# A Mamba block and a routed feed-forward on one core: ScalarE scales the residual rows, TensorE adds them to the output product, and the end and the head run in another order

## The diff under test

In the middle, ScalarE gets a new piece `c1_xs`, which writes the rows of x times their scale into `rr`. `c1_wout` first adds `rr` to its bank by a matmul with the identity and then adds the output product; VectorE's `c1_rr` only takes the moments, from PSUM, and `c1_n` reads PSUM too. Some pieces stand behind other units in PLAN, the working banks are handed out by a fixed table, and the mask banks come free once ScalarE has copied them. In the head, the copies `diags` stand ahead of the first `dx` and no longer behind unit 2; the first norm comes ahead of other work, the first `ld` is split in two, `zx2` comes after `wx`, and `first_coef` between the two `dx`. At the end, `hm_1@5` and `hm_2@5` (GpSimd) and `w2a@5` and `w2b@5` (TensorE) move from LAST to TAIL, `c2_gb` of chunks 4 and 5 moves from GpSimd to VectorE's TAIL, and TAIL has another order, with `y14 y15` at TensorE's front. The last chunk keeps its own `t_rr` on VectorE.

```diff
                 ["zx1a", "c2_ohT"],
                 ["c1_wout"],
                 ["zx1b", "mask_0"],
-                ["zx2", "zx3", "mask_1"],
-                ["a_tr", "mask_2"],
-                ["wx"],
-                [],
+                ["zx2", "zx3"],
+                ["mask_1"],
+                ["wx", "mask_2"],
+                ["a_tr"],
                 ["w2a"],
                 ["w2b"],
                 ["ld", "c1_tr"],
...
             ],
             "act": [
                 ["w1_1"],
-                ["w1_2"],
+                ["w1_2", "c1_xs"],
                 ["zx0"],
                 ["c2_ohT", "c2_n4"],
                 [],
                 ["zx1", "mask_0", "a_norm"],
-                ["silu_x", "silu_z", "mask_1"],
-                ["a_xT", "mask_2", "c1_n"],
-                ["coef", "hi"],
-                [],
+                ["silu_x", "silu_z"],
+                ["mask_1", "c1_n"],
+                ["mask_2", "coef", "hi"],
+                ["a_xT"],
                 ["mid"],
                 ["c1_xf"],
                 ["c1_xfT", "dt_act"],
...
                 ["a_rstd"],
                 ["c2_out"],
                 ["c1_rs", "hm_0"],
-                ["hm_1"],
-                ["c1_x1"],
+                [],
+                ["c1_x1", "hm_1"],
                 ["rem1", "hm_2"],
                 ["c1_xrs"],
                 ["S"],
...
         }
...
         HEAD = {
-            "pe": """a_tr@0 out_and_x zx0a@0 zx0b@0 zx1a@0 zx1b@0 zx2@0 first_ld wx@0 first_b:0 first_b:1 zx3@0 a_tr@1""",
-            "act": """winT:0 first_norm a_xT@0 a_norm@1 first_silu:0 first_silu:1 dt_act@0 decays:0 hi@0 decays:1 mid@0 silu_z@0
+            "pe": """a_tr@0 out_and_x zx0a@0 zx0b@0 zx1a@0 zx1b@0 first_ld:0 first_ld:1 wx@0 zx2@0 first_b:0 first_b:1 zx3@0 a_tr@1""",
+            "act": """first_norm winT:0 a_xT@0 a_norm@1 first_silu:0 first_silu:1 dt_act@0 decays:0 hi@0 decays:1 mid@0 silu_z@0
                 a_xT@1""",
-            "dve": """a_stats@0 taps a_stats@1 first_norm winT:1 winT:2 x_copies negated sel out_copy first_dx first_coef""",
+            "dve": """a_stats@0 taps first_norm a_stats@1 winT:1 winT:2 x_copies negated sel out_copy diags first_dx:0 first_coef
+                first_dx:1""",
             "pool": "a_rstd@0 a_rstd@1 rem1@0 S@0",
             "sync": "c_store@0 c_load0@0 c_load1@0 c_load2@0",
         }
 
         LAST = {
             "pe": ["mix@5", "w1_2@4", "c2_o1@5 c2_ohT@4", "c1_wout@6", "mask_0@4 c2_score@5", "mask_1@4 mask_2@4", "w1_0@5",
-                   "w1_1@5 c2_ohT@5", "w1_2@5", "w2a@4", "w2b@4", "c1_tr@6 mask_0@5", "mask_1@5 mask_2@5", "skip@7", "w2a@5",
-                   "w2b@5"],
-            "act": ["w1_1@4", "c2_xm@5", "w1_2@4", "c2_ohT@4 c2_n4@3 c2_tanh@5", "", "mask_0@4", "mask_1@4 mask_2@4",
+                   "w1_1@5 c2_ohT@5", "w1_2@5", "w2a@4", "w2b@4", "c1_tr@6 mask_0@5", "mask_1@5 mask_2@5", "skip@7", "",
+                   ""],
+            "act": ["w1_1@4", "c2_xm@5 c1_xs@6", "w1_2@4", "c2_ohT@4 c2_n4@3 c2_tanh@5", "", "mask_0@4", "mask_1@4 mask_2@4",
                     "c1_n@6 w1_0@5", "w1_1@5 c2_ohT@5", "w1_2@5", "", "c1_xf@6", "c1_xfT@6 mask_0@5",
                     "mask_1@5 mask_2@5 c2_n3@4", "", ""],
             "dve": ["", "c2_gstats@3 c2_oh@4", "gate@6", "", "", "c1_rr@6", "c2_oh@5", "", "", "c1_xstats@6", "", "",
                     "c2_zstats@4", "", "", ""],
             "pool": ["", "c2_grs@3", "", "", "c2_out@3", "c1_rs@6 hm_0@4", "hm_1@4", "c1_x1@6", "hm_2@4", "c1_xrs@6", "", "",
-                     "c2_rs@4 hm_0@5 hm_1@5", "hm_2@5", "c2_gb@4", ""],
+                     "c2_rs@4 hm_0@5", "", "", ""],
             "sync": ["", "c_load3@7", "", "c_load4@7", "c2_out@3", "c_load5@7", "", "c_load6@7", "", "c_load7@7", "", "",
                      "", "", "", ""],
         }
 
         TAIL = {
-            "pe": """mix:0 o1:0 w22:0 y14 score:0 y15 w01:0 wout:0 wout:1 ohT:0 m01:0 m2:0 w2:0 tr:0 tr:1 mix:1 mix:2
-                mix:3 o1:1 o1:2 o1:3 score:1 w22:1 w01:1 ohT:1 w01:2 w01:3 m2:1 m01:1 score:2 score:3 w2:1 ohT:2
-                ohT:3 w22:2 m01:2 w22:3 m2:2 m2:3 m01:3 w2:2 w2:3""".split(),
-            "act": """xm:0 tanh:0 h2:0 c2_n3@5 h01:0 c2_n4@4 ohTc:0 n1:0 n1:1 xf:0 xf:1 xfT:0 xfT:1 c2_n4@5 n3:0 xm:1 xm:2
-                xm:3 tanh:1 tanh:2 tanh:3 h2:1 n4:0 h01:1 ohTc:1 h01:2 h01:3 ohTc:2 ohTc:3 h2:2 h2:3 n3:1 n4:1 n3:2
-                n3:3 n4:2 n4:3""".split(),
-            "dve": """c2_zstats@5 c2_gstats@4 gate:0 gate:1 oh:0 rr:0 rr:1 hm2:0 x1:0 hm01:0 x1:1 c2_gstats@5 z:0 g:0 oh:1
-                out:0 hm2:1 hm01:1 oh:2 oh:3 z:1 hm01:2 hm2:2 hm2:3 hm01:3 g:1 z:2 z:3 out:1 g:2 g:3 out:2 out:3""".split(),
-            "pool": """c2_rs@5 c2_grs@4 r1:0 c2_out@4 r1:1 c2_gb@5 r2:0 r2:1 c2_grs@5 r3:0 c2_out@5 r4:0 r3:1 r4:1 r3:2
-                r3:3 r4:2 r4:3""".split(),
+            "pe": """y14 y15 mix:0 wout:0 wout:1 o1:0 w01:0 score:0 w22:0 w2a@5 w2b@5 ohT:0 m01:0 m2:0 tr:0 w2:0 mix:1
+                tr:1 o1:1 w01:1 score:1 mix:2 mix:3 ohT:1 w22:1 m01:1 m2:1 o1:2 o1:3 score:2 score:3
+                w2:1 ohT:2 w22:2 w22:3 m2:2 m01:2 ohT:3 w01:2 w01:3 m2:3 m01:3 w2:2 w2:3""".split(),
+            "act": """xm:0 c2_n4@4 tanh:0 h01:0 n1:0 n1:1 h2:0 ohTc:0 xf:0 xfT:0 xf:1 xm:1 xfT:1 tanh:1 c2_n3@5 h01:1 xm:2
+                ohTc:1 h2:1 xm:3 tanh:2 tanh:3 c2_n4@5 n3:0 ohTc:2 h2:2 h2:3 ohTc:3 h01:2 h01:3 n3:1
+                n4:0 n4:1 n3:2 n3:3 n4:2 n4:3""".split(),
+            "dve": """c2_gb@4 c2_gstats@4 gate:0 gate:1 rr:0 rr:1 oh:0 x1:0 x1:1 hm01:0 hm2:0 c2_zstats@5 oh:1 c2_gb@5
+                c2_gstats@5 z:0 hm2:1 hm01:1 oh:2 oh:3 z:1 hm2:2 g:0 hm2:3 hm01:2 hm01:3 g:1 z:2 z:3
+                out:0 out:1 g:2 g:3 out:2 out:3""".split(),
+            "pool": """hm_1@5 hm_2@5 c2_grs@4 c2_out@4 r1:0 r1:1 r2:0 r2:1 c2_rs@5 c2_grs@5 r3:0 c2_out@5 r3:1 r4:0 r4:1
+                r3:2 r3:3 r4:2 r4:3""".split(),
             "sync": "c2_out@4 c2_out@5 store:0 store:1 store:2 store:3".split(),
         }
         TAIL_BANK = {
-            "mix": (0, 1, 0, 2), "o1": (0, 0, 1, 2), "w22": (1, 1, 2, 1), "score": (0, 0, 1, 0),
-            "w01": (1, 3, 1, 2), "wout": (2, 3), "ohT": (0, 0, 0, 1), "m01": (0, 3, 0, 0), "m2": (1, 0, 2, 3),
-            "w2": (0, 3, 1, 0), "tr": (1, 0),
+            "mix": (0, 2, 3, 2),
+            "wout": (1, 0),
+            "o1": (2, 2, 5, 2),
+            "w01": (3, 0, 5, 0),
+            "score": (1, 2, 3, 1),
+            "w22": (2, 3, 3, 1),
+            "ohT": (1, 0, 2, 3),
+            "m01": (1, 0, 4, 2),
+            "m2": (2, 4, 2, 1),
+            "tr": (3, 0),
+            "w2": (1, 0, 0, 1),
         }
         LATE = [(CHUNKS - 1, 0), (CHUNKS - 1, 1)]
         PAIRS = [(CHUNKS - 2, 0), (CHUNKS - 2, 1), (CHUNKS - 1, 0), (CHUNKS - 1, 1)]
...
         WIN_BANKS = -(-(TAPS * HALVES + HALVES) // NT)
         setup_banks = y_ps + [bu_ps] + b_ps
 
-        IN_W = ("a_tr zx0a zx1a zx2 zx3 wx ld c1_wout c1_tr mix c2_o1 c2_score c2_ohT w1_0 w1_1 w1_2 mask_0 mask_1 mask_2"
-                " w2a").split()
-        W_BANK_OF = {name: i % W_BANKS for i, name in enumerate(p for row in PLAN["pe"] for p in row if p in IN_W)}
+        W_BANK_OF = dict(w1_2=0, zx0a=2, zx1a=1, c2_ohT=0, c1_wout=2, mask_0=0, zx2=1, zx3=0, mask_1=1, a_tr=2, mask_2=1,
+                         wx=0, w2a=0, ld=1, c1_tr=2, mix=2, c2_o1=1, w1_0=2, c2_score=1, w1_1=2)
...
+            def c1_xs(n, par):
+                act.wait_ge(s[f"xres_loaded{par}"], 8 * (n - par) + 16)
+                wait(act, "a_rstd", n)
+                wait(act, "c1_wout", n - 1)
+                for t in range(NT):
+                    last = nc.scalar.activation(rr[:, t, :], xres[:, par, t, :], ACT.Copy, scale=roots[:, n % 4, 1, t:t + 1])
+                last.then_inc(s["c1_xs"], 1)
+
             def c1_n(n, par):
                 wait(act, "c1_rs", n)
                 wait(act, "c1_x1", n - 1)
-                norm(n1, rr, 1, "c1_n")
+                norm(n1, tok("c1_wout"), 1, "c1_n")
...
-            def first_dx():
+            def first_dx(i):
                 wait(dve, "a_silu", 0)
-                for i in range(HALVES):
-                    wait(dve, "a_dt", 0, i + 1)
-                    nc.vector.tensor_tensor(dx[:, 0, i, :], dt[:, 0, i, :], xc[:, 0, i, :], ALU.mult).then_inc(s["a_dx"], 1)
+                wait(dve, "a_dt", 0, i + 1)
+                nc.vector.tensor_tensor(dx[:, 0, i, :], dt[:, 0, i, :], xc[:, 0, i, :], ALU.mult).then_inc(s["a_dx"], 1)
...
             def c1_rr(n, par):
 
                 wait(dve, "c1_wout", n)
-                wait(dve, "c1_n", n - 1)
-                dve.wait_ge(s[f"xres_loaded{par}"], loads(n, par))
-                for t in range(NT):
-                    last = nc.vector.scalar_tensor_tensor(out=rr[:, t, :], in0=xres[:, par, t, :],
-                                                          scalar=roots[:, n % 4, 1, t:t + 1], in1=tok("c1_wout")[:, t, :],
```

(55 more changed lines are left out.)

## The program it belongs to

```python
def attn(x, g, W_in, W_out, conv_w, conv_b, W_x, W_dt, b_dt, A_log, D):
    residual = x
    xn = x * rsqrt(mean(x * x) + 1e-6) * g
    x_s, z = split(xn @ W_in.T)                      # 2 x 256 features
    xc = silu(causal_depthwise_conv(x_s, conv_w, 4 taps) + conv_b)
    B, C, log_dt = split(xc @ W_x.T)                 # 16, 16 and 1
    dt = softplus(log_dt @ W_dt.T + b_dt)
    h[t] = exp(-dt * exp(A_log)) * h[t-1] + dt * B * xc   # 256 x 16 states
    y = sum_over_states(h * C)
    return residual + ((y + xc * D) * silu(z)) @ W_out.T

def ffn(x, mix_kernel, W1, b1, W2, b2, Wo1, bo1, Wo2, bo2, gamma, beta):
    xm = three_tap_mix(x, mix_kernel)                # over the sequence
    paths = (xm @ W1[p] + b1[p]) @ W2[p] + b2[p]     # 9 paths of width 32
    best = argmax(tanh(xm @ Wo1 + bo1) @ Wo2 + bo2)
    return layernorm(x + paths[best]) * gamma + beta

x = x + layernorm(attn(layernorm(x)))
x = x + layernorm(ffn(layernorm(x)))
```

## Baseline

| | before |
|---|---|
| median of 3 runs | 600.09 us (599.9 to 600.93) |
| the profiled execution's own time | 603.05 us |
| its span | 601.3 us |
| mean granted TensorE clock | 0.955 |
| VectorE busy | 552.4 us (92%) |
| TensorE matmuls busy | 500.0 us (83%) |
| GpSimd busy | 474.3 us (79%) |
| ScalarE busy | 369.3 us (61%) |

### One profiled run, no edit

How to read it: one execution, slowest core, us unless ns; L and a number is a source line. 1 busy time by engine, 2 the same in 40 slices (tenths; PEclk the granted TensorE clock), 3 DMA queues, 4 the chain that set the end, 5 groups by cost and what they waited for, 6 DMA issues and landing times. The chain is left out here.

```text
span 601.3 us, 6454 instructions
## 1 busy us (share of the span) xinstructions
PE 500.0 (83%) x1541; PEld 239.7 (40%) x1541; DVE 552.4 (92%) x1028; ACT 369.3 (61%) x635; POOL 474.3 (79%) x450
## 2 busy tenths in 40 slices
PE   4887779767886899799988998899989994987693
PEld 2333324323342344254434444434434341444562
DVE  5399999999999999999999999999999999885646
ACT  3775863676458645966596857784696563533452
POOL 5058886798689968799889999899799978685713
PEclk9979999999999999989998999999999999899585
DMA  4051231223212221113022322222211213000100
GB/s 95 17 195 71 73 105 71 70 72 102 74 71 73 96 78 71 38 71 105 36 88 72 106 71 87 68 80 84 81 45 70 88 41 117 1 0 1 36 9 28
DMA packets 27589, 41.43 MB, mean 69 GB/s; under 512 B 5718, under 2 KB 19232, under 8 KB 27552
## 3 DMA queue, kind: packets, MB, share of 16 engines
q1 hardware_dynamic: 26752, 40.75, 20.5%
q10 hardware_dynamic: 800, 0.27, 0.2%
HBM read 38.65 MB, written 2.36 MB: 68 GB/s over the span
## 5 line engine op out<-in xcount | busy, mean ns | idle before, releaser
L645 POOL TENSOR_TENSOR prod<-h,csb 128x1024 f32<-128x1024 f32 x128 | 301.4, 2357 | 53.0 <-issue 29.1
L1449 PE MATMUL y_ps<-prod,ident 128*128 128x512 f32 x512 | 243.3, 599 | 1.8 <-DVE yg L1041 1.5
L837 ACT ACTIVATE decay<-dt,nega 128x512 f32<-128x512 f32 x256 | 167.2, 711 | 13.2 <-DVE h L1115 12.9
L1449 PEld LDWEIGHTS y_ps<-prod,ident 128*128 128x128 f32 x512 | 98.7, 194 | 84.1 <-issue 77.7
L1107 DVE TENSOR_TENSOR bu_ps<-b_ps,dx 128x512 f32<-128x512 f32 x128 | 86.5, 676 | 3.1 <-PE b_ps L1440 1.9
L1107 DVE TENSOR_TENSOR b_ps<-b_ps,dx 128x512 f32<-128x512 f32 x128 | 88.1, 688 | 0.0
L1440 PE MATMUL b_ps<-S,sel 99*128 99x512 bf16 x126 | 49.7, 395 | 39.0 <-DVE h L1115 38.9
L1115 DVE TENSOR_TENSOR_SCAN h<-decay,carry,bu_ps 128x512 f32<-128x512 f32 x64 | 81.3, 1271 | 0.0
L1115 DVE TENSOR_TENSOR_SCAN h<-decay,carry,b_ps 128x512 f32<-128x512 f32 x64 | 80.3, 1255 | 0.0
L1115 DVE TENSOR_TENSOR_SCAN h<-decay,bu_ps 128x512 f32<-128x512 f32 x64 | 77.5, 1210 | 0.1
L1115 DVE TENSOR_TENSOR_SCAN h<-decay,b_ps 128x512 f32<-128x512 f32 x64 | 76.4, 1194 | 0.0
(11 more groups left out here) (201 smaller groups left out, 685.0 us busy)
## 6 DMA issues: line engine op xcount, KB each, us to landing
csb<-c_rows SPq DMA_DIRECT2D x64, 512.0 KB, 3.7
xa<-in_L_attn_x_dram SPq DMA_DIRECT2D x8, 256.0 KB, 5.1
xres<-in_L_attn_x_dram SPq DMA_DIRECT2D x8, 256.0 KB, 4.8
out_dram<-ob SPq DMA_DIRECT2D x6, 256.0 KB, 2.5
out_dram<-ob SPq DMA_DIRECT2D x4, 128.0 KB, 1.8
win_n<-in_L_attn_W_in_dram ACTq DMA_DIRECT2D x1, 256.0 KB, 4.2
c_rows<-coef SPq DMA_DIRECT2D x8, 32.0 KB, 1.6
w<-in_L_ffn_W_dram SPq DMA_DIRECT2D x3, 48.0 KB
```

The costliest lines, as they stand in the source:

```text
L645: last = nc.gpsimd.tensor_tensor(prod[:, u % RING, :, :], h[:, u % RING, :, :], cbc, ALU.mult)
L837: nc.scalar.activation(decay[:, place, i, :], dt[:, par, i, :], ACT.Exp, scale=nega[:, i, u:u + 1]).then_inc(s["decay_ready"], 1)
L1449: last = nc.tensor.matmul(y_ps[i][:, :], ident[:, :], prod[:, u % RING, i, :], start=(u == 0), stop=(u == NS - 1))
```

## Timing with the edit

Faster: a run takes 3.3% less time than it did.

| | before | changed |
|---|---|---|
| median | 600.0 us (599.43 to 600.93) | 580.19 us (579.15 to 582.59) |
| ratio to before | | 0.9674, 95% interval 0.964 to 0.9708 |
| span of the profiled execution | 601.3 us | 577.4 us |
| VectorE busy | 552.4 us (92%) | 546.2 us (95%) |
| TensorE busy | 500.0 us (83%) | 498.6 us (86%) |

A forecast was written before the change was run, and what follows sets the result against it. The prediction took VectorE to bound the middle, busy 64.62 us of a stretch of 65 us. It summed 600.1 - 6 (middle) - 3 (copies) - 1.5 (head) - 4 (end) = 585.6 us, say 585 us, range 578 to 591 us.

The forecast's parts named there:

- The end: After the last scan: without `c2_gb` and with `y14 y15` first, the gate comes some 6 us earlier; counted as 4 us.
- The middle: Chunks bound by VectorE: 7.7 us of adds leave it, 1.5 us taken back for late banks and products; gain 6 us.
- The copies moved into the head's wait: Copies `diag_mk`, 2.77 us of the bound middle, move into VectorE's 8.95 us wait for the first `dt`; gain 3 us.
- The head: Start: first `ld` not behind `zx2`, coefficients between the two `dx`, earlier norm; first unit starts about 1.5 us earlier.

## Afterwards

### Why the time came out below the forecast, inside its range

The forecast was 585 us with a range of 578 to 591 us; measured were 580.19 us, 0.9674 of before (0.964 to 0.9708). The direction and the range held; of the four terms one was too large and two were too small, and one more part of the gain, 2.55 us, was not forecast. That these nearly cancelled is in part luck: the middle was put some 4 us too high, while end, head and last chunk together were put some 7 us too low. The parts as measured below come to some 18 of the 19.8 us.

**The main cause.** The largest part of the 20 us is the new order of the end: with the old end put back in the changed kernel it took 587.59 us, 7.4 us more. What that order does is to let the steps of the last chunk (the gate `yg`; `rr`, the sum with the residual rows; `x1`, the row plus its first norm; `xf`, the second norm) go ahead of most of the older chunk's pieces in all four lists, so that `xf` starts 15.3 us after the last scan, 23.4 us with the old end put back and 24.5 us before; from there to the end every kernel takes another 34 to 38 us. In the changed kernel, moving only `x1` back behind the older chunk's masked products (`hm`) gave 585.25 us, moving only the output product back behind four older pieces, with `rr` behind `oh`, gave 586.31 us. What the new banks of the end and the passes moved to VectorE bring by themselves no run shows.

**The end, forecast at 4 us: too small, and for a reason that was only part of it.** The step said that the gate could come 6 us earlier once GpSimd's last product no longer stood behind two passes of the older chunk, and the last two adds stood first. The gate did come 7.5 us earlier after the last scan, but with the gate alone moved in the kernel before, the time stayed at 600.08 us: the output product was still behind other pieces, and `rr` moved by 1.4 us. With that moved as well, 599.98 us: `x1` then stood behind a product that waited 4.06 us for a mask. In lists that run in order an early start is kept only if no later step of the same chain stands behind a waiting piece on any engine. In the changed kernel it was kept: of the 9.2 us that `xf` came earlier, 7.5 us are the gate's and 1.7 us were gained between the two (12.0 us from gate to `xf` before, 10.4 us changed).

**The middle, forecast at 6 us: too large.** VectorE's adds went, 7.7 us of busy time, and the chunk was bound by VectorE; that was right. Wrong was the size of what TensorE takes back, put at 1.5 us. VectorE's idle time between the first and the seventh gate (there is one gate a chunk; this is the middle) rose from 1.9 to 6.2 us, and with the adds back on VectorE and all else new the kernel took 582.25 us, so that the named change is worth 2.1 us, hardly more than the spread of the runs. With only TensorE's product with the identity left out it took 574.64 us and VectorE's idle time was 2.2 us: that product, 0.86 us a chunk and 6.0 us in seven, costs 5.5 us in all, nearly its whole length. The two runs fit together, as they lie 7.6 us apart and the adds take 7.7 us. So the kernel behaves as if TensorE had hardly any room for it, though before TensorE was busy for 340 of the middle's 385 us and VectorE for 383.

How the product makes VectorE late is seen in part. It stands ahead of a chain that goes round the engines: the moments, ScalarE's norm, `x1` and `hm` (the hidden values times their mask) on GpSimd, and back to TensorE, which in one chunk waits 3.3 us for `hm` and then works at the lower clock (12 matmuls in 2.93 us, 1.50 us at the full clock) while VectorE waits for its banks. Without the product TensorE still waited for `hm`, 9.5 us in the middle in place of 12.5 us, but VectorE's waits for TensorE's banks, 4.2 us, were gone and the clock was 0.99 in place of 0.97; how much of the 5.5 us is the clock and how much the product's own time stays open. The Trainium skill's page "TensorE: Matmul & The Clock Gate", Part 1, says that the array's clock is halved to 1.2 GHz after idle time and comes back after busy time; the trace agrees, with a granted clock of 0.50 from 247 to 252 us, right behind that wait.

**The copies moved into the head's wait, forecast at 3 us: right.** From the first scan to the first gate the time fell from 68.59 to 65.50 us, 3.09 us; the copies `diag_mk` took 2.77 us of it before. No run moved them alone.

**The head, forecast at 1.5 us: too small.** The first scan started at 25.89 us and not at 29.19 us, 3.30 us; three other profiles with the old head had it at 29.2, 30.1 and 30.4 us, five others with the new one at 25.9 to 26.5 us. The forecast named one product (0.95 us), the earlier norm and the coefficients between the two `dx`, and put them at 1.5 us together. The trace shows more: the first `dt` comes 2.44 us earlier (21.15 against 23.59 us), and the coefficients, at 22.77 us against 26.09 us, no longer wait for the second `dx`. No run took these apart.

**From the seventh gate to the last scan, not in the forecast: 2.55 us.** With the adds back on VectorE and all else new, this stretch took 53.64 us against 55.68 us before: 2.0 us are the single wait of VectorE for a bank of TensorE (1.9 us before), which was gone there. The other 0.5 us come with the new way of adding: 1.1 us of adds less, and 0.5 us of that wait again. Which of the new places of pieces or banks ended the wait no run shows.

### What to carry to other kernels

Where engines run fixed lists, follow the last chunk through all of them and look for the first step that every later one hangs on (here the second norm): the time of that step, and not that of the first early one, sets the end, and one piece left behind a waiting one takes the whole gain (600.0 us in the kernel before with gate, output product and `rr` early) or most of it (5.1 of 7.4 us with `x1` late). When work is moved off an engine that is 99% busy onto one that is 88 to 93% busy, as TensorE was here, price it at close to its full length and not as if it fell into idle time: seven products of 0.86 us, 6.0 us, cost 5.5 us. Test both by putting back one place in one list.

### What the runs showed of the hardware

- GpSimd and VectorE hold each other up on some operations. The three copies `diag_mk` took 2.77 us beside GpSimd's product and 0.67 us when GpSimd was idle. In the changed kernel's end the second pass of `c2_gb` on VectorE took 2.71 us beside the last product (2.65 us) and 0.69 us at 551.8 us without one, and the multiplies of `b_ps` with `dx` kept their 0.68 us beside GpSimd's products. The Trainium skill's page "SBUF — State Buffer", section "SBUF: two separate sides", says that the two engines share a pair of ports that one holds for a whole instruction, and names VectorE's operations with two SBUF inputs or in a mode with two ports; the trace agrees, as `c2_gb` reads two tensors in SBUF and the multiply with `dx` reads one in PSUM. The 2 us that the pass lost stood ahead of the last gate in VectorE's list, but the trace shows no cost of it there: TensorE's last adds, for which the gate waits too, ran until 532.78 us, and the gate began at 532.88 us.
- The clock granted to TensorE differs between executions of the same kernel: the mean over the span was 0.949 to 0.964 in 19 executions of the kernel before. Its worth depends on where it falls. With six products of no use put into a wait of TensorE in the end of the kernel before, it was 1.00 from the last scan to `xf`, the last chunk's second norm, where it had been 0.88, but `xf` came no earlier behind the sum `rr` and the time was 600.44 us, no different. Behind `xf` the work took longer where the clock was lower: with the new end 34.2 us to the end at a clock of 1.00 in the first 24 us, and 36.9 us at 0.86 with `x1` moved back in VectorE's list.
